# Attention: the order of the eight matmuls that make one score block

## What was changed

The score products of the four heads are issued one after the other, and their four masks behind them. Before, the order was two products, two masks, two products, two masks. The wait for VectorE's second reduction of the block before still stands ahead of the third product, which is now ahead of all masks. The signal for a pair of heads follows the second mask of the pair, as before. Arithmetic and instruction counts of the block stay as they are.

```diff
-            for two in range(2):
-                heads = (2 * two, 2 * two + 1)
-                after(pe, s_cm, 2 * nth(G, t) - 1 + two if nth(G, t) else 0)
-                for h in heads:
-                    pe.matmul(psc[:, h, 0:keys], qa[0:97, G, h, t * P:(t + 1) * P], ka[0:97, G, 0:keys],
-                              start=True, stop=False)
-                for h in heads:
-                    ins = pe.matmul(psc[:, h, keys - P:keys], identb[:], laterb[:], start=False, stop=True)
-                ins.then_inc(s_sc, 1)
+            for h in range(GROUP):
+                if h % 2 == 0:
+                    after(pe, s_cm, 2 * nth(G, t) - 1 + h // 2 if nth(G, t) else 0)
+                pe.matmul(psc[:, h, 0:keys], qa[0:97, G, h, t * P:(t + 1) * P], ka[0:97, G, 0:keys],
+                          start=True, stop=False)
+            for h in range(GROUP):
+                ins = pe.matmul(psc[:, h, keys - P:keys], identb[:], laterb[:], start=False, stop=True)
+                if h % 2 == 1:
+                    ins.then_inc(s_sc, 1)
```

## What the kernel has to compute

```python
x = x + 0.5 * _L0_ffn_ref(_layernorm(x), ...)
x = x + _L0_attn_ref(_layernorm(x), wq, wk, wv, wo)
x = x + 0.5 * _L0_ffn_ref(_layernorm(x), ...)

# in _L0_attn_ref: 32 query heads, 8 key/value heads of 32, CHUNK = 16, s = 512
scores = jnp.einsum('bhqd,bhkd->bhqk', q, k) / math.sqrt(HEAD_DIM)
causal = k_pos <= q_pos
masked = jnp.where(causal[None, None], scores, NEG)
chunk_max = padded.reshape(b, N_HEADS, s, n_chunks, CHUNK).max(axis=-1)
_, topk_idx = jax.lax.top_k(chunk_max, k_top)            # k_top = 8
chunk_mask = jnp.any(topk_idx[..., None] == jnp.arange(n_chunks), axis=-2)
tok_mask = jnp.repeat(chunk_mask, CHUNK, axis=-1)[..., :s]
allowed = causal[None, None] & (tok_mask | init_mask[None, None] | recent_mask[None, None])
attn = jax.nn.softmax(jnp.where(allowed, scores, NEG), axis=-1)
out = jnp.einsum('bhqk,bhkd->bhqd', attn, v)
```

## Where the time went without the edit

| | |
|---|---|
| time, median of 3 runs | 645.14 us (644.84 to 645.27) |
| the profiled execution | 649.71 us |
| span of its slowest core (core 6) | 647.9 us |
| spans of the eight cores | 641.0 to 647.9 us |
| TensorE busy (matmul) | 594.1 us, 92% of the span |
| VectorE busy | 496.9 us, 77% |
| ScalarE busy | 422.0 us, 65% |
| GpSimd busy | 97.4 us, 15% |

### Its profile

The page is one execution under the profiler, slowest core; times in us unless marked ns, Lnnn a source line. Parts: engine busy times, 40 slices in busy tenths (PEclk is TensorE's granted clock), DMA queues, the critical chain, the costliest instruction groups (busy, mean ns, idle before and its releaser), DMA issues.

```text
span 647.9 us, 8580 instructions; the slowest of 8 cores (641.0 to 647.9 us)
## 1 busy us (share of the span) xinstructions
PE 594.1 (92%) x3277; PEld 464.9 (72%) x3277; DVE 496.9 (77%) x837; ACT 422.0 (65%) x437; POOL 97.4 (15%) x101
## 2 busy tenths in 40 slices
PE   0498999999999999999797949999999899999997
PEld 0366778787878888888685835455467899997886
DVE  5989999999996899976745899889657666555442
ACT  6669998998984999972167855666751444444330
POOL 0000000000000000000148744557640000000000
PEclk9788989999999999999898976999999999999999
DMA  8962444444448655445414130112052554445531
GB/s 250 319 237 98 163 166 191 162 167 190 163 165 289 210 195 197 165 175 162 170 42 122 49 129 19 49 34 67 34 166 72 178 180 163 163 164 166 192 130 65
DMA packets 31017, 97.51 MB, mean 150 GB/s; under 512 B 4176, under 2 KB 5328, under 8 KB 30624
## 3 DMA queue, kind: packets, MB, share of 16 engines
q1 hardware_dynamic: 30560, 96.40, 43.3%
q0 software_dynamic: 416, 0.56, 0.3%
HBM read 70.73 MB, written 26.21 MB: 150 GB/s over the span
## 4 chain that ended last, share of the span: by engine, by line
PE 63%; ACT 20%; DVE 11%; DMA 3%; issue 2%; POOL 0%; SPq 0%; DVEq 0%; ACTq 0%
ACT f_wf L702 16%; PE f_ps L982 16%; PE f_ps L1316 10%; PE f_ps L1341 10%; PE f_ps L460 5%; PE at_po L1730 4%; PE at_psc L1744 3%; PE at_pst L1710 3%; PE f_ps L1013 3%; PE at_psc L1687 2%; DVE at_cm L1599 2%; DMA qkv_wnat<-w_qkv 2%; ACT qkv_qa L323 1%; DMA f_wf<-codes 1%; PE f_ps L970 1%
## 5 line engine op out<-in xcount | busy, mean ns | idle before, releaser
L702 ACT ACTIVATE f_wf<-f_wf 128x2048 f32<-128x2048 f32 (+1 forms) x144 | 244.4, 1763 | 16.5 <-DVE f_wf L824 15.5
L982 PE MATMUL f_ps<-f_xt,f_hilo 128*128 128x512 f32 x528 | 132.3, 409 | 3.0 <-DVE f_hilo L847 3.0
L982 PEld LDWEIGHTS f_ps<-f_xt,f_hilo 128*128 128x128 f32 x528 | 105.9, 201 | 28.0 <-DVE f_hilo L847 3.4
L1013 PE MATMUL f_ps<-f_hilo,f_ht 128*128 128x512 f32 x528 | 121.7, 389 | 0.0
L1013 PEld LDWEIGHTS f_ps<-f_hilo,f_ht 128*128 128x128 f32 x528 | 99.2, 188 | 21.3
L1176 DVE TENSOR_TENSOR f_hilo<-f_wf,f_hilo 128x1024 fp32r<-128x1024 f32 x44 | 53.9, 1225 | 41.5 <-ACT f_hilo L1265 41.4
L1265 ACT ACTIVATE f_hilo<-f_wf 128x1024 fp32r<-128x1024 f32 x44 | 46.4, 1055 | 33.7 <-PE f_ps L1341 31.8
L1316 PE MATMUL f_ps<-f_xt,f_hilo 128*128 128x256 f32 x528 | 66.6, 282 | 0.0
L1316 PEld LDWEIGHTS f_ps<-f_xt,f_hilo 128*128 128x128 f32 x528 | 64.7, 188 | 0.2
L1341 PE MATMUL f_ps<-f_hilo,f_ht 128*128 128x512 f32 x264 | 62.4, 395 | 0.0
L1341 PEld LDWEIGHTS f_ps<-f_hilo,f_ht 128*128 128x128 f32 x264 | 49.2, 188 | 11.8
(11 more groups left out here) (174 smaller groups left out, 782.8 us busy)
## 6 DMA issues: line engine op xcount, KB each, us to landing
f_wf<-codes SPq DMA_DIRECT2D x44, 512.0 KB, 4.7
weights<-f_wf SPq DMA_DIRECT2D x44, 512.0 KB, 2.6
f_wf<-weights SPq DMA_DIRECT2D x44, 512.0 KB, 3.4
qkv_wnat<-w_qkv SPq DMA_DIRECT2D x12, 512.0 KB, 5.3
at_wnat<-w_o SPq DMA_DIRECT2D x8, 512.0 KB, 3.4
f_under_h<-x SPq DMA_DIRECT2D x4, 512.0 KB, 8.6
f_under_x<-x SPq DMA_DIRECT2D x1, 2048.0 KB, 12.5
x<-f_under_x SPq DMA_DIRECT2D x8, 256.0 KB, 3.4
```

The costliest lines, as they stand in the source:

```text
L702: act.activation(chunk(i), chunk(i), ACT.Prelu, scale=scale, bias=bias, alpha=alpha).then_inc(s_chain, 1)
L982: pe.matmul(out, w[wi][:, k, :], xt[:, xi, k, :], start=(k == 0 and wi == 0 and xi == 0), stop=False)
L1013: ins = pe.matmul(out, ht[:, hi, j, t * P:(t + 1) * P], w[wi][:, jj, :], start=(j == 0 and hi == 0 and wi == 0), stop=False)
```

## Expected

TensorE was taken to bound the kernel from 404 us to the attention's end, VectorE setting the pace from 380 to 404 us. Sum: 645.14 - 0.8 + 0.4 = 644.7 us, range 643.4 to 646.2 us.

## On the chip

The kernel now needs 2.1% more time.

The changed kernel takes 659.7 us (median of four; three took 658.96 to 659.91 us) against 645.2 us before (644.84 to 645.5 us): a ratio of 1.0211, 95% interval 1.0177 to 1.0245. All eight cores are slower: their spans are 651.7 to 657.2 us, where they were 641.0 to 647.9 us. Executions that a visibly lower clock on some of the cores slowed (here the fourth, of 689.46 us) are left out of the ratios and the comparisons, with every kernel.

A forecast was written before the change was run, and what follows sets the result against it.

The forecast's parts named there:

- TensorE bounds the middle of the attention: From 404 us to the attention's end TensorE is the bound, busy for 22.00 of 22.00 us from 426 to 448.
- a block saves 0.08 us on weight loads: Score block: the third product follows a product, not a short mask, saving 0.08 us; ten TensorE-bound blocks give 0.8 us.
- VectorE starts later at the beginning of the attention and one transpose with it, 0.4 us once: Attention's start: the reduction at 399.61 us starts 0.4 us later and moves the transpose at 404.34 us by 0.4 us.
- the slack of 1.2 us takes that, and nothing waits: Steady state: the first signal comes 0.43 us later, within the 1.2 us between penalties (424.51 us) and transpose (425.70 us).
- the low clock would stay where it was: TensorE's clock of 0.64 was placed between 380 and 404 us, where VectorE sets the pace.
- The forecast's own way to slower: Low clock lasts longer as TensorE idles; three early handovers slip 0.43 us each: 646.4 us; slower by over 0.2%: chance 0.16.

## Afterwards

### Why the prediction was wrong

The forecast was 644.7 us with a range of 643.4 to 646.2 us, "no change"; the kernel took 659.7 us. The main cause: the first pair's signal, 0.46 us later, moved VectorE's short penalty instructions, its last step before TensorE transposes the penalties, from just ahead of a block of GpSimd work to just inside it. There VectorE is held until GpSimd's running instruction ends, once for each of four key heads on every core, and TensorE waits for it. The number that shows it: with the old order of matmuls untouched and only that signal moved, the kernel takes 658.3 to 658.9 us; with the new order and GpSimd made to wait until VectorE has written the penalties, it takes 642.5 to 643.8 us.

- **That TensorE bounds the middle of the attention: right.** It was busy for 22.00 of 22.00 us from 426 to 448 us. This is why each wait put in front of it counts in full.
- **That a block saves 0.08 us on weight loads: nearly right in size, without effect on the time.** The chain moves by 1.37 us a block where it moved by 1.43 us, a saving of 0.06 us. With GpSimd waiting for VectorE under both orders, the attention stage takes 103.5 us in the new order and 103.1 us in the old one, so the saving does not reach the time; why it does not stays open.
- **That VectorE starts later at the beginning of the attention and one transpose with it, 0.4 us once: hardly seen.** The early waits of TensorE in front of transposes are 1.5 us in the kernel before and some 1.6 us in the changed one. The reduction that was read as released by the masks, at 399.61 us, was not waiting for them: VectorE's chain of waits ran without a break through its own instruction on the block before, to 399.70 us.
- **That "the slack of 1.2 us takes that, and nothing waits": this is the step that failed.** It treated VectorE's chain as something that shifts by 0.43 us and stays as long as it is. The slack was counted from VectorE's last row to TensorE's next one, and the GpSimd rows between them were passed over. In the kernel before, at the place that the forecast read, the last penalty instruction began at 424.29 us and GpSimd at 424.59 us. At the next such place the instruction began at 435.20 us, and GpSimd began 0.73 us of work at 435.29 us and 2.37 us more at 435.98 us. The margin was 0.30 us at the first of the four places and at most 0.10 us at the three others, on every core, not 1.2 us. In the changed kernel the instruction took 2.37 us instead of 0.22 us, and TensorE stood for 1.9 us, four times.
- **That the low clock would stay where it was: wrong, as a consequence.** The forecast's own way to slower was a longer low clock at the attention's start. It came later, behind the waits: from 451 to 457 us the granted clock was 0.50, the lower of the two levels, where before it was 1.00. With the same holds but TensorE kept at work through the four waits by extra matmuls, it stayed at 1.00 and the kernel took 653.25 us. Of a stage that grew by 13.2 us, 7.6 us are the waits and 5.6 us the clock.

The trace of before had the warning:

```profile
398.52 0.64 POOL L1521 TENSOR_SCALAR_AFFINE_SELECT at_prob<-at_prob 128x512 f32<-128x512 f32 x1 [1.35 <-ACT at_prob L1549]
...
398.58 0.60 DVE L1613 SCALAR_TENSOR_TENSOR at_added<-at_m,at_added 128x4 f32<-128x4 f32 x1
```

Line L1613, the first of the three short VectorE instructions that end with the penalties, took 0.60 us there where its siblings take 0.17 us, and it lay under a GpSimd instruction from 398.52 to 399.16 us. The Trainium skill names the mechanism in "SBUF — State Buffer", section "Who interferes with whom": a VectorE instruction with two inputs in SBUF contends with a GpSimd instruction that reads SBUF, and the second to issue blocks fully until the first has finished. The traces agree: the four long instructions have two SBUF inputs, begin behind a GpSimd subtraction that reads SBUF, and end 0.08 to 0.09 us behind it. Cutting the subtraction of 1024 columns into two instructions cut the hold from 2.37 to 1.29 us.

### What to carry to other kernels

Before you call time between two rows slack, look at what the other engines do inside it: a signal moved by less than half a microsecond can cost most of the longest instruction that the work behind it falls under, here 1.9 us of 2.4 us at each of four places, and as much as 5.6 us of low clock on top. Where VectorE and GpSimd work at the same time on data in SBUF, fix their order with a wait rather than leave it to a margin of 0.09 us; one wait of GpSimd, which was not on the path, took the time from 659.7 us to between 642.5 and 643.8 us and also made the kernel before some 2 us quicker. An instruction that takes ten times the median of its line was a hold here: it is counted as busy, not as idle, so it shows in the maximum of its line and nowhere in the waits of its engine.

### What the runs showed of the hardware

- The size of the held instruction did not matter: one on 4 columns took 0.74 us and one on 64 columns 2.37 us, each as long as GpSimd's instruction in front of it. Between two GpSimd instructions in a row, VectorE got one instruction in (L1615, at 434.14 us, as the first ended).
- Not every VectorE instruction is held. In the kernel before, the reciprocal (one input, 1.75 us from 436.35 us on) ran beside GpSimd's subtraction (435.98 to 438.35 us) and took the 1.75 us that it takes elsewhere. But one input is no safe mark: L1608 (TENSOR_SCALAR, one input, four columns, median 0.17 us) took 0.61 us from 402.57 us on, under GpSimd's subtraction from 400.78 to 403.16 us.
- A wait of about 2 us in a TensorE that is otherwise full did not always lower its clock. On the slowest core of the changed kernel it stayed at 1.00 after the first of four (422.1 to 424.0 us), was 0.64 in the 3 us that followed the second, and was 0.50 for 6 us, from 451 to 457 us, after the third. On core 1 it had already fallen after the first, to 0.60 from 421 to 424 us.
